# Criss-cross attention: early moments over 20 items, six fillers ahead of the first projection, alpha's steps behind the first pair

## What was changed

Three edits: the moments gathered early cover 20 items rather than 24 (the late ones 12 rather than 8); six fillers rather than nine stand behind the matmul of the late moments, and the four behind alpha's matmul go; alpha's matmul, its two ScalarE steps and its five VectorE steps move behind the first pair of the second pass on each of their engines.

```diff
@@ -53,8 +53,8 @@
     EXPS_BEHIND = 4
     MASKS_AHEAD = 4
     READY = 3
-    EARLY_ITEMS = 24
-    WARM, SCORE_WARM, JOIN_WARM = (9, 9, 4), 7, (2, 8, 4)
+    EARLY_ITEMS = 20
+    WARM, SCORE_WARM, JOIN_WARM = (9, 6), 7, (2, 8, 4)
     ROW_SUM_BANKS, SCORE_BANKS = 4, 5
     Z_EVERY, Z_FIRST = 3, 1
     QUAD = 4
@@ -480,9 +480,6 @@
             pe.matmul(moment_bank, group_late[:], moments.rearrange("p a k -> p (a k)"), start=False, stop=True,
                       skip_group_check=True).then_inc(stat_pe, 1)
             keep_warm(WARM[1])
-            pe.wait_ge(stat_dve, 14)
-            pe.matmul(stat_bank[:, 2 * KC:3 * KC], mean_f[:], sq, start=True, stop=True).then_inc(stat_pe, 1)
-            keep_warm(WARM[2])
 
             def project_own(u):
                 i = items_of(u)[0]
@@ -533,6 +530,8 @@
                         last = pe.matmul(bias_qk_bank[:, 0:1], wqk[:, k], neg_mean[:, k:k + 1], start=(k == 0),
                                          stop=(k == KC - 1))
                     last.then_inc(bias_done, 1)
+                    pe.wait_ge(stat_dve, 14)
+                    pe.matmul(stat_bank[:, 2 * KC:3 * KC], mean_f[:], sq, start=True, stop=True).then_inc(stat_pe, 1)
                 for j in own_behind(u):
                     row_scores(j)
 
@@ -695,11 +694,6 @@
             act.dma_start(bias_out[:], bv_rows).then_inc(late_in, 16)
             act.dma_start(ident_f[:], ident).then_inc(late_in, 16)
 
-            act.wait_ge(stat_dve, 20)
-            nc.scalar.activation(log_sq, sum_sq, ACT.Ln).then_inc(stat_act, 1)
-            act.wait_ge(stat_act, 3)
-            nc.scalar.activation(alpha, log_sq, ACT.Exp, scale=-0.5).then_inc(stat_act, 1)
-
             top, bottom = slice(0, CQ), slice(CQ, P)
 
             def high_pair(u):
@@ -753,6 +747,11 @@
                     high_own(u)
                 else:
                     high_pair(u)
+                if u == 0:
+                    act.wait_ge(stat_dve, 20)
+                    nc.scalar.activation(log_sq, sum_sq, ACT.Ln).then_inc(stat_act, 1)
+                    act.wait_ge(stat_act, 3)
+                    nc.scalar.activation(alpha, log_sq, ACT.Exp, scale=-0.5).then_inc(stat_act, 1)
                 if exps_behind(u) is not None:
                     exps(exps_behind(u))
                 if own_unit(u - 1):
@@ -906,15 +905,6 @@
                                         ).then_inc(wqk_ready, 1)
             link(nc.vector.tensor_scalar(neg_mean, mean_g, -1.0, None, ALU.mult))
             dve.sem_inc(mean_ready, 1)
-            assert count[0] == 18
-            dve.wait_ge(stat_pe, 4)
-            link(nc.vector.tensor_reduce(half[:, 0:1], stat_bank[:, 2 * KC:3 * KC], AXX, ALU.add))
-            link(nc.vector.tensor_scalar(sum_sq, half[:, 0:1], TINY, None, ALU.add))
-            dve.wait_ge(stat_act, 4)
-            link(nc.vector.tensor_scalar(alpha, alpha, X_SCALE, None, ALU.mult))
-            link(nc.vector.reciprocal(inv_alpha, alpha))
-            link(nc.vector.tensor_scalar(w_scale, norm_s, inv_alpha, W_SCALE, ALU.mult, ALU.mult))
-            dve.sem_inc(w_scale_ready, 1)
             dve.wait_ge(bias_done, 1)
             nc.vector.scalar_tensor_tensor(out=bias_qk, in0=bias_qk_bank[:, 0:1], scalar=1.0, in1=bqk_s,
                                            op0=ALU.mult, op1=ALU.add)
@@ -985,6 +975,18 @@
                     dve.wait_ge(x_high_act, act_highs(f))
                 low(f)
 
+            def scales_of_parts():
+
+                assert count[0] == 18
+                dve.wait_ge(stat_pe, 4)
+                link(nc.vector.tensor_reduce(half[:, 0:1], stat_bank[:, 2 * KC:3 * KC], AXX, ALU.add))
+                link(nc.vector.tensor_scalar(sum_sq, half[:, 0:1], TINY, None, ALU.add))
+                dve.wait_ge(stat_act, 4)
+                link(nc.vector.tensor_scalar(alpha, alpha, X_SCALE, None, ALU.mult))
+                link(nc.vector.reciprocal(inv_alpha, alpha))
+                link(nc.vector.tensor_scalar(w_scale, norm_s, inv_alpha, W_SCALE, ALU.mult, ALU.mult))
+                dve.sem_inc(w_scale_ready, 1)
+
             for u in range(UNITS):
                 if exps_behind(u) is not None:
                     tops(exps_behind(u))
@@ -992,6 +994,8 @@
                     low_own(u)
                 else:
                     low_pair(u)
+                if u == 0:
+                    scales_of_parts()
                 if u == 1:
                     dve.wait_ge(late_in, LATE)
                     for side in (top, bottom):
```

## The program it belongs to

```python
def _criss_cross(q, k, v):                      # x: (4, 512, 128, 128), float32
    e_row = jnp.einsum('bchw,bchi->bihw', q, k)
    e_col = jnp.einsum('bchw,bcjw->bjhw', q, k)
    e_col = jnp.where(diag, -jnp.inf, e_col)
    attn = softmax(concatenate([e_row, e_col], axis=1), axis=1)
    a_row, a_col = attn[:, :w], attn[:, w:]
    return einsum('bihw,bchi->bchw', a_row, v) + einsum('bjhw,bcjw->bchw', a_col, v)

q, k, v = (proj(W, b)(_gn(x)) for W, b in ((Wq, bq), (Wk, bk), (Wv, bv)))
x = x + _criss_cross(q, k, v)                   # _gn: 32 groups of 16 channels, mean and variance
```

## Baseline

| | before |
|---|---|
| median of three runs | 562.05 us |
| the profiled execution's own time | 544.75 us |
| its span (slowest core, 5) | 543.2 us |
| spans of the eight cores | 537.7 to 543.2 us |
| TensorE busy | 403.3 us (74%) |
| VectorE busy | 405.4 us (75%) |
| ScalarE busy | 329.4 us (61%) |
| GpSimd busy | 208.9 us (38%) |
| HBM traffic over the span | 227 GB/s |

### Its profile

How to read it: one execution, slowest core, us unless ns; L and a number is a source line. 1 busy time by engine, 2 the same in 40 slices (tenths; PEclk the granted TensorE clock), 3 DMA queues, 4 the chain that set the end, 5 groups by cost and what they waited for, 6 DMA issues and landing times.

```text
span 543.2 us, 11916 instructions; the slowest of 8 cores (537.7 to 543.2 us)
## 1 busy us (share of the span) xinstructions
PE 403.3 (74%) x3984; PEld 247.7 (46%) x3984; DVE 405.4 (75%) x561; ACT 329.4 (61%) x631; POOL 208.9 (38%) x179
## 2 busy tenths in 40 slices
PE   0000000089999997998776769999999999999997
PEld 0000000073345542766675745555555555555553
DVE  0099978964457676688989889887877787797773
ACT  0000000003469999776677689888888888888882
POOL 0000000007064553418989984444434444453330
PEclk9999999999999999899999999999999999999999
DMA  7899999837998813601776858788788887888762
GB/s 216 307 335 340 344 339 340 271 106 230 330 343 305 282 62 75 237 2 40 234 231 217 230 173 220 245 233 238 226 233 233 233 235 233 231 238 231 232 203 86
DMA packets 33514, 124.11 MB, mean 228 GB/s; under 512 B 3760, under 2 KB 4528, under 8 KB 27184
## 3 DMA queue, kind: packets, MB, share of 16 engines
q1 hardware_dynamic: 31824, 121.65, 71.7%
q10 hardware_dynamic: 1632, 1.70, 1.2%
HBM read 106.56 MB, written 16.78 MB: 227 GB/s over the span
## 4 chain that ended last, share of the span: by engine, by line
PE 59%; DMA 14%; DVE 13%; ACT 6%; issue 5%; POOL 2%; ACTq 0%; DVEq 0%; POOLq 0%; SPq 0%
PE banks L647 20%; PE banks L492 10%; PE banks L651 10%; DVE region L872 8%; DMA tail<-x_chan_dram 6%; DMA scal<-bqk_dram 4%; PE banks L506 4%; DMA feed<-x_rows_dram 4%; PE banks L607 3%; PE banks L611 3%; PE banks L609 3%; ACT tail L747 3%; PE banks L467 2%; DVE parts L978 2%; POOL parts L429 1%
## 5 line engine op out<-in xcount | busy, mean ns | idle before, releaser
L429 POOL TENSOR_SCALAR parts<-feed,scal 128x1024 f16<-128x1024 f32 (+1 forms) x61 | 76.5, 1255 | 81.5 <-DMA feed<-x_cols_dram 77.6
L978 DVE SCALAR_TENSOR_TENSOR parts<-feed,scal,parts 128x1024 f16<-128x1024 f32 x61 | 93.0, 1529 | 7.4 <-POOL parts L429 6.8
L647 PE MATMUL banks<-wv_high,work 128*128 128x512 f16 x256 | 97.1, 379 | 0.4 <-ACT work L798 0.4
L647 PE MATMUL banks<-wv_low,work 128*128 128x512 f16 x256 | 97.0, 379 | 0.0
L607 PE MATMUL banks<-work,parts 128*128 128x64 f16 (+1 forms) x512 | 63.8, 201 | 16.3 <-DVE work L1048 6.5
L790 ACT ACTIVATE banks<-feed 64x512 f32<-64x512 f32 x128 | 75.4, 589 | 0.8
L473 PE MATMUL banks<-small,group_f 128*128 128x4 f32 x2 | 0.6, 352 | 94.7 <-DVE small L853 94.7
L780 ACT ACTIVATE banks<-region 128x512 f32<-128x512 f32 x64 | 68.3, 1068 | 1.7
L1066 DVE SCALAR_TENSOR_TENSOR resb<-banks,bias_out 128x512 f32<-128x512 f32 x64 | 44.1, 690 | 31.6 <-PE banks L651 30.7
L651 PE MATMUL banks<-wv_high,work 128*128 128x512 f16 x256 | 65.7, 379 | 0.0
L611 PE MATMUL banks<-work,parts 128*128 128x64 f16 (+1 forms) x512 | 63.8, 201 | 0.0
(11 more groups left out here) (149 smaller groups left out, 937.6 us busy)
## 6 DMA issues: line engine op xcount, KB each, us to landing
feed<-x_cols_dram SPq DMA_DIRECT2D x64, 512.0 KB, 5.3
region<-x_chan_dram SPq DMA_DIRECT2D x29, 1024.0 KB, 25.0
tail<-x_chan_dram SPq DMA_DIRECT2D x20, 1024.0 KB, 16.7
out_dram<-resb SPq DMA_DIRECT2D x64, 256.0 KB, 5.5
feed<-x_rows_dram SPq DMA_DIRECT2D x28, 512.0 KB, 4.6
region<-x_chan_dram SPq DMA_DIRECT2D x12, 256.0 KB, 17.7
region<-x_rows_dram SPq DMA_DIRECT2D x4, 512.0 KB, 8.0
resb<-wv_dram ACTq DMA_DIRECT2D x1, 1024.0 KB, 5.5
```

Source lines behind the costliest of these rows:

```text
L429: nc.gpsimd.tensor_scalar(x_high(f)[:, rows], tile_at(f)[:, rows], alpha, 1.0, ALU.mult, ALU.mult).then_inc(x_high_pool, 1)
L647: pe.matmul(out_bank[n % 3], y_high[n % 2][:, k * P:(k + 1) * P], right[:, k], start=False, stop=False, skip_group_check=True)
L978: nc.vector.scalar_tensor_tensor(out=low_parts_of, in0=x, scalar=alpha, in1=high, op0=ALU.mult, op1=ALU.subtract).then_inc(x_ready, 1)
```

## A guess before measuring

It took one serial stretch, from the end of the statistics to the first projection, as the bound, with TensorE nearly gapless behind it: 2.3 + 2.4 - 0.6 - 0.3 = 3.8 us less, so 558.2 us, range 540.0 to 560.5 us.

## Measured

Run time went up by 3.1%.

| | before | after |
|---|---|---|
| median, measured side by side | 554.27 us (4 runs: 545.23 to 562.76) | 562.48 us (4 runs: 562.35 to 562.74) |
| ratio, 95% interval | | 1.0308 [1.0255, 1.0361], slower |
| timed again on another chip, beside before | 544.79 us (17 runs) | 559.55 us (14 runs) |
| ratio there, 95% interval | | 0.9978 [0.9953, 1.0003], no difference |

The two ratios can't be understood without one fact: in some executions of either kernel one or more pairs of neighbouring cores (0 and 1, 2 and 3, ...) are granted a lower TensorE clock through much of the second pass, which makes their span 18 to 19 us longer, and only the second ratio compares executions without it.

A forecast was written before the change was run, and what follows sets the result against it.

The forecast's parts named there:

- The tail of the statistics: End of the statistics on VectorE: one instruction behind the last load, 2.8 us less; larger late aggregate 0.46 back; net 2.3.
- The fillers: TensorE ahead of the first projection: six fillers end at 117.7 us, so the scaled weights set the start; 2.4 us less.
- Half clock in the first projection: First projection now starts before TensorE became quick near 119.2 us; at half speed until then it gives back 0.6 us.
- Alpha's steps between the first pairs: Second pass: alpha's steps hold ScalarE and VectorE about 1.5 us between the first two pairs; 0.3 us more TensorE idle.
- The time named for the other side: Fewer fillers leave TensorE at half speed through the first two pairs, about 7 us more, tail gains nothing: 564.5 us.

The follow-up runs named there:

- first two sessions: Side-by-side timings of follow-up kernels and the kernel before; before took 559.76 us (median of 25 runs) in the first, 544.79 us (17 runs) in the second.
- third session: Changed kernel without fillers ahead of the first projection, timed beside the kernel before: 548.76 us against 544.46 us (13 runs), ratio 1.0067.

## Afterwards

### Why the prediction was wrong

The forecast was 558.2 us, 3.8 us less than the median before, as the sum of four terms. The median measured is 562.48 us, 3.1% over those runs of the kernel before that had no core at the low clock. Two things were wrong: the gain of 3.8 us didn't come, at either level of the clock, and the share of executions with slowed cores was taken to stay as it was.

**The main cause of the measured outcome is a low granted clock, 0.81, on one to three pairs of cores, which the kernel before meets too; that the change makes it more frequent is likely, not shown.** In the profiled execution cores 4 to 7 were granted 0.81 of the clock from about 120.5 to 279 us and took 558.7 to 560.8 us; cores 0 to 3 took 541.3 to 542.7. All six executions of that measurement had such cores, in one to three pairs, and by their times two of five of the kernel before. At that level nothing was gained either: 562.2 to 562.8 us after, 562.05 and 562.76 us before. Timed again beside it, undisturbed executions of the changed kernel took 0.9978 [0.9953, 1.0003] of the kernel before: no measurable difference. The share of executions with such cores was 15 of 20 for the changed kernel and 26 of 60 for the one before, over all sessions. The counts go with the early moments, if with anything: with 20 items and some fillers 32 of 43 executions had them (the changed kernel, the same with thirteen fillers, with alpha's steps ahead, and the early moments alone), with 24 items 33 of 81 (before, six fillers alone, and the changed kernel with 24 items). A difference that large, either way, would come by chance about once in 1,700 times if executions were independent; that wasn't checked, the sessions used different chips, and the grouping was made with the counts known. It also leaves out the kernel with 20 items and no fillers (1 of 8); with it the counts are 33 of 51 against 33 of 81, once in 80 times. Within one session on one chip the counts were 12 of 17 with 20 items against 21 of 46 with 24, and within another 14 of 20 against 7 of 17: each the same way, each about once in 10. Six or thirteen fillers and alpha's place made no difference that these counts show. The prediction put both levels into its range and left the share of each as it was; its upper end, 560.5 us, was the low-clock level less a gain, so the gain that didn't come is what put the result outside, by 2 us.

In eight profiled executions the low clock fell on those seven pairs of cores, and only those, that began the first projection at full clock within 0.9 us of each other by each core's own count, which is good to about 0.2 us. With all fillers ahead of the first projection left out, so that it began at half clock, 1 of 32 pairs was slowed. That early moments over 20 items bring the cores of a pair into step, because VectorE then catches up with the loads, was argued from the traces, not shown.

The terms of the sum, at full clock:

1. *The tail of the statistics, 2.8 us less, 0.46 us back for the larger aggregate.* The failing step was "the end should follow the last load by one instruction". With the early moments sooner VectorE did catch up and waited 1.14 us for a load at 105.8 us, but the loads' last pieces land close together and six instructions of 0.6 us were left behind that wait. On the mean of the eight cores the statistics ended at 110.35 us after and 110.8 before; in one session, at 108.7 and 108.9 us with 20 items and 109.1 and 109.4 with 24. That is 0.5 us. The aggregate grew from 1.06 to 1.50 us, as forecast, so the net is about nothing instead of 2.3. With 20 items alone the full-clock cores took 0.46 us more than before. The 2.8 us had been read from core 5, one of the two latest (112.3 us); core 0 ended at 109.0 us with 24 items already, after waiting 3.7 us in all for loads from 70 us on.

2. *The fillers, 2.4 us less.* The failing step was to take the fillers of one core for those of all. It is right for three cores of eight: 1, 5 and 6 had slow fillers (0.45 to 0.47 us each), since their clock rose only at 118.2 to 119.3 us, and came to the projection 5.5 to 5.8 us behind the late moments' matmul. The other five, whose clock had risen by 112.5 us, had fillers of 0.25 us and came to it 3.5 us behind, almost as the weights came. After, all eight stand at 3.4 to 3.6 us. The mean gain is 0.9 us (4.32 to 3.41 us). With six fillers alone the full-clock cores gained 0.1 us, as five of the eight traced then began the projection ahead of the rise and took 4.0 to 4.3 us for it instead of 3.65. Core 0 before, with its nine fillers in 2.25 us, timeline:

```profile
111.19 0.36 PE L480 MATMUL banks<-small,group_late 128*128 128x8 f32 x2 [0.47 <-DVE small L885]
111.40 2.25 PE L467 MATMUL banks<-mean_f 128*128 128x128 f32 x18
```

3. *Half clock in the first projection, 0.6 us back.* Its mechanism was right and its size varies from core to core: 0 us on seven cores, 2.2 us on core 0, where the clock was granted at 0.5 from 114.5 to 121.3 us and the projection, begun at 116.86, took 5.86 us instead of 3.65. In all 72 cores traced the projection took, within 0.05 us, 3.65 us and half of the time from its start to the recorded rise of the clock. With no fillers at all that was 5.3 to 6.4 us on the eight cores, and the kernel took 1.0067 [1.0043, 1.0091] of before. The Trainium skill's page "TensorE: Matmul & The Clock Gate", Part 1, describes this gate between 1.2 and 2.4 GHz and warns that the moment of the rise varies between runs; the traces agree, and have it vary between the cores of one execution too: from 109.9 to 119.3 us in the one before.

4. *Alpha's steps between the first pairs, 0.3 us more.* Mis-sized by a factor of three: from the bias matmuls to the first of the core's own items the path grew from 18.8 to 19.7 us, 0.9 us. Alpha's matmul puts 0.22 us ahead of the second pair; ScalarE begins the second pair's keys only at 125.59 us, behind alpha's two steps, so the fourth pair waits 0.41 us, and the rest of the delay comes at the fifth. The pair named in the forecast, the third, no longer waits. With alpha's steps ahead again full-clock cores took 538.54 us against 539.23, 0.7 us less.

So at full clock the terms are about 0, -0.9, +0.3 and +0.9 us on the mean: nothing gained, where -3.8 was forecast. The full-clock cores agree: 539.23 us after, 539.15 before. The time named for the other side, 564.5 us, was near the measured one by accident: its mechanism, half clock through the first two pairs, isn't what happened, and by its own terms (7 us more, 2.4 less, 0.3 more) it would have been 567.0 us.

### What to carry to other kernels

Read a wait or a duration that the sum rests on from all cores of the execution, not from the slowest alone: the filler rate and the idle time here differed from core to core, and a gain on three of eight cores was taken for one on all. When a serial head ends in small steps on several engines, a step moved behind the first unit of a pipeline with two buffers is paid for by a later unit; here 0.9 us for a chain of 1.9 us on VectorE and ScalarE (124.55 to 126.42 us on core 1). On a program for all cores, look at the clock of each core before believing a ratio, and count how often a low clock comes with each version beside comparing the times without it.

### What the runs showed of the hardware

- A third level of the granted clock, 0.81. In the seven pairs traced it fell on both cores of a pair together, 4 to 6 us behind the starts of their first projections, and it ended 158 to 161 us later on every core, while TensorE was at its matmuls. It made the own items' projection 73.5 us instead of 60.3. The Trainium skill's page "TensorE: Matmul & The Clock Gate", Part 1, "Seeing it yourself", states a peak-current limiter that takes a whole die to 13/16 of the clock (0.8125, 1.95 GHz) once three of its cores run dense matmuls. The level agrees. The unit doesn't: single pairs fell, the other pair of the die staying at 0.98 to 1.00, and no core fell without its neighbour (in one execution a pair stood at 0.965 and 0.971 on the mean, with spans of 550.7 and 551.6 us, so it was low for a part of the time). Nor does the condition: in more than half of the executions of the kernel before, all eight cores kept a mean of 0.98 or more, with TensorE busy for 403 us in the one profiled.
- Three executions of the kernel before, of 42 in the first two sessions, took 587 to 605 us, with pairs at a mean clock of 0.84 to 0.90; two of the third session's 13 were like that (586 and 605 us), and one each with early moments over 20 items alone (586 us) and with alpha's steps ahead again (590 us). They weren't profiled, and what made them longer stays open.
- A window's granted clock can say 1.00 where TensorE is at half clock. With no fillers core 5's window from 117 to 120 us does, while its projection took 6.36 us instead of 3.65. The trace's first record of the clock on that core is the rise to full at 122.0 us; the window lies ahead of it, where there is no record. Half clock from the start at 116.48 until 122.0 us makes an estimate of 3.65 + 5.5 / 2 = 6.4 us.

```profile
117.00:120.00 3.00, 3.00 (x10) 0.87 (x8) 0.00 (x1) 0.00 (x0) 0.00 (x0) 1.00 0.98 276
```
